# Two conditioned attention layers on 8 cores: 20 loads joined into 13, first conditioning weights moved to ACT's queue, new order and filling

**Trace summary.** One profiled execution on the slowest core, in us unless ns is written; L12 is line 12 of the kernel. 1 busy time (PEld: TensorE's weight loads), 2 busy tenths in 40 slices (PEclk: granted clock), 3 DMA queues, 4 the chain that ended last, 5 costly groups with the idle time before them and its releaser, 6 DMA issues.

```text
span 80.9 us, 2518 instructions; the slowest of 8 cores (77.4 to 80.9 us)
## 1 busy us (share of the span) xinstructions
PE 71.0 (88%) x982; PEld 53.9 (67%) x982; DVE 54.9 (68%) x168; ACT 42.3 (52%) x129; POOL 29.0 (36%) x76
## 2 busy tenths in 40 slices
PE   4977989999998499999698999999999999889900
PEld 4965943637556328848566898989898888867500
DVE  0330397399939524898678799979897994975320
ACT  0064009175275922329947654779372466999100
POOL 5563328079995600253027884000000034340000
PEclk9999999999999957999999999999999999999996
DMA  0969999999720000000000000000000000001240
GB/s 11 127 161 263 186 226 344 272 327 352 271 100 26 4 0 0 8 0 0 0 0 8 0 0 0 0 8 0 8 0 0 8 0 8 0 0 46 90 132 4
DMA packets 3118, 6.05 MB, mean 75 GB/s; under 512 B 793, under 2 KB 1689, under 8 KB 2850
## 3 DMA queue, kind: packets, MB, share of 16 engines
q1 hardware_dynamic: 2384, 4.31, 16.3%
q10 hardware_dynamic: 722, 1.58, 9.3%
HBM read 5.35 MB, written 0.52 MB: 73 GB/s over the span
## 4 chain that ended last, share of the span: by engine, by line
PE 44%; ACT 14%; DMA 12%; DVE 8%; POOL 6%; issue 6%; SPq 4%; POOLq 0%
DMA mask_col<-in_mask_by_key 12%; PE psum L384 9%; ACT h L906 8%; PE psum L376 6%; PE psum L556 5%; PE psum L524 5%; PE psum L395 4%; PE psum L370 3%; POOL x_all L876 3%; ACT k_e L927 3%; PE psum L467 3%; PE psum L572 3%; PE psum L545 2%; ACT h_tanh L977 2%; PE psum L480 2%
## 5 line engine op out<-in xcount | busy, mean ns | idle before, releaser
L906 ACT ACTIVATE h<-psum,film 128x64 f32<-128x64 f32 x32 | 10.3, 412 | 2.0 <-PE psum L370 1.9
L384 PE MATMUL psum<-x_t,wk_sb 128*128 128x128 f32 x64 | 9.8, 301 | 0.0
L376 PE MATMUL psum<-wo_sb,h_silu 128*128 128x256 f32 x32 | 8.5, 396 | 0.9 <-DVE h_silu L610 0.6
L897 ACT ACTIVATE x_t<-psum,cols 128x128 f32<-128x128 f32 x16 | 6.4, 451 | 5.1 <-PE psum L370 5.1
L376 PE MATMUL psum<-wqv_sb,x_t 128*128 128x512 f32 x16 | 9.1, 698 | 0.0
L384 PEld LDWEIGHTS psum<-x_t,wk_sb 128*128 128x128 f32 x64 | 8.6, 208 | 0.6 <-issue 0.2
L823 POOL TENSOR_TENSOR e_var<-e_mv,eps_col 128x1 f32<-128x1 f32 x4 | 0.8, 209 | 18.9 <-DVE e_mv L787 18.9
L376 PEld LDWEIGHTS psum<-wo_sb,h_silu 128*128 128x128 f32 x32 | 5.5, 189 | 2.6 <-DVE h_silu L610 1.1
L366 PE MATMUL psum<-ones_bf 99*128 99x128 bf16 x70 | 6.3, 232 | 0.4 <-issue 0.2
L366 PEld LDWEIGHTS psum<-ones_bf 99*128 99x128 bf16 x70 | 5.2, 105 | 1.9 <-issue 1.2
L959 ACT ACTIVATE probs<-scores 128x512 f32<-128x512 f32 x8 | 4.8, 634 | 2.7 <-DVE scores L771 2.7
(11 more groups left out here) (113 smaller groups left out, 152.1 us busy)
## 6 DMA issues: line engine op xcount, KB each, us to landing
film_w_sb<-in_film_w SPq DMA_DIRECT2D x2, 1024.0 KB, 15.7
wqv_sb<-in_wqv ACTq DMA_DIRECT2D x1, 512.0 KB, 7.3
row_bc<-in_rows ACTq DMA_DIRECT2D x2, 256.0 KB, 11.5
wqv_sb<-in_wqv SPq DMA_DIRECT2D x1, 512.0 KB, 15.1
out<-x_all SPq DMA_DIRECT2D x4, 128.0 KB, 2.3
x_all<-in_x SPq DMA_DIRECT2D x2, 128.0 KB, 4.9
wk_sb<-in_wk ACTq DMA_DIRECT2D x1, 256.0 KB, 4.3
x_all<-in_x SPq DMA_DIRECT2D x1, 256.0 KB, 8.7
```

The costliest lines, as they stand in the source:

```text
L376: mm = pe.matmul(dst, x_t[:, k, :], weights[:, k, :], start=(k == 0), stop=(k == HALVES - 1))
L384: mm = pe.matmul(dst[:, c], weights[:, k, c], x_t[:, k, :], start=(fresh and k == 0), stop=(k == HALVES - 1), skip_group_check=not fresh)
L897: ins = act.activation(x_t[:, t, half, :], ps[:, half * P:(half + 1) * P], ACT.Identity, bias=column(f"norm_bias{layer}", half), scale=col ...
L906: ins = act.activation(h[:, t, half, T * s:T * s + T], part(half, s), ACT.Identity, bias=film[layer][:, 1, half, n:n + 1], scale=film[laye ...
```

**Timings so far.**

| what | value |
|---|---|
| time, median of 3 (lowest, highest) | 83.19 us (81.99, 84.59) |
| profiled execution, its own time | 82.65 us |
| its span, slowest core (core 3) | 80.9 us |
| spans of the 8 cores | 77.4 to 80.9 us |
| mean granted TensorE clock by core | 0.946 to 0.998 |
| PE, DVE, ACT, POOL busy on core 3 | 88%, 68%, 52%, 36% of the span |
| DMA | 3118 packets, 6.05 MB |

**Reference program.**

```python
def layer0(x, emb, src_mask):                 # x (64, 64, 256), 16 heads of 16
    xn = layernorm(x); q, k, v = xn @ Wq + bq, xn @ Wk + bk, xn @ Wv + bv
    k, v = where(mask, -inf, k), where(mask, 0, v)
    q, k = softmax(q over a head's channels), softmax(k over tokens)
    y = q @ (k^T v)                           # per head
    scale, shift = split(silu(emb) @ film_W + film_b)     # emb (64, 512), film_W (512, 512)
    h = layernorm(y) * (1 + scale) + shift
    return x + silu(h) @ Wo + bo
def layer1(x, emb, src_mask):                 # the same frame, with softmax(q k^T + mask) v as attention
    ...
```

**Change tried.** Loads: the vectors `columns`, the second mask by key and the value bias of layer 1 become one load `small`; the rows of biases, broadcast over partitions before, are stored repeated and travel behind `wqv0` and `wo0`; the three weights of layer 1 are one load `w1`; x is loaded in two parts instead of three. Each partition of a joined load is one contiguous run. The first 1 MB of conditioning weights (`film_w0`) goes out on ScalarE behind `wo0`. The order, the banks and the filling are new; the operations are the same. The diff, cut (`BANK` and most of `START` left out):

```diff
     "pe": dict(
-        x_t0=(6, 17, 29, 42),
-        k0=(11, 25, 41, 61),
-        qv0=(21, 30, 43, 62),
-        cond=(80,),
-        qk_t=(63, 72, 79, 100),
-        att0=(88, 92, 97, 111),
+        x_t0=(6, 24, 30, 37),
+        k0=(11, 35, 42, 51),
+        qv0=(17, 38, 52, 53),
+        cond=(25,),
+        qk_t=(60, 72, 94, 99),
+        att0=(88, 91, 103, 108),
...
-        film0=(94,),
+        film0=(73,),
...
     "pool": dict(
-        x_bias=(33, 40, 47, 49),
-        k0_norm=(37, 56, 75, 89),
-        q0=(52, 59, 71, 85),
+        x_bias=(32, 39, 44, 48),
+        k0_norm=(56, 68, 77, 81),
+        q0=(46, 63, 84, 90),
...
-        bias_v1=(31, 32, 65, 67),
+        bias_v1=(10, 12, 14, 54),
...
 FILL = {
-    "k0": (5, 0, 0, 0),
-    "x_t0": (0, 5, 0, 0),
-    "y0": (0, 0, 0, 4),
-    "y_t0": (0, 0, 17, 0),
-    "out0": (3, 0, 2, 0),
-    "x_t1": (9, 0, 0, 0),
+    "k0": (5, 2, 0, 0),
+    "out0": (26, 0, 5, 0),
+    "x_t1": (15, 0, 0, 0),
+    "y1": (3, 0, 0, 0),
...
             sp.dma_start(x_all[:, 0, :], x[:, 0, :]).then_inc(x_in[0], 16)
-            sp.dma_start(cols[:, :], columns).then_inc(columns_in, 16)
-            sp.dma_start(x_all[:, 1, :], x[:, 1, :]).then_inc(x_in[1], 16)
-            sp.dma_start(x_all[:, 2:TILES, :], x[:, 2:TILES, :]).then_inc(x_in[2], 16)
+            sp.dma_start(small_sb[:, :], small).then_inc(small_in, 16)
+            sp.dma_start(x_all[:, 1:TILES, :], x[:, 1:TILES, :]).then_inc(x_in[1], 16)
             sp.dma_start(mask1_add[:, :], mask1).then_inc(mask1_in, 16)
             sp.dma_start(cond_sb[:, :], cond).then_inc(cond_in, 16)
-            sp.dma_start(mask1_col[:, :], mask1_by_key).then_inc(mask1_col_in, 16)
-            sp.dma_start(bv1_par[:, :], bias_v1_rows).then_inc(bv1_in, 16)
-            sp.dma_start(film_w[0][:, :, :], film_w0).then_inc(film_w_in[0], 16)
-            sp.dma_start(wk[1][:, :, :], wk1).then_inc(wk_in[1], 16)
-            sp.dma_start(wqv[1][:, :, :], wqv1).then_inc(wqv_in[1], 16)
+            sp.dma_start(w1_sb[:, :], w1).then_inc(w1_in, 16)
             sp.dma_start(film_w[1][:, :, :], film_w1).then_inc(film_w_in[1], 16)
-            sp.dma_start(wo[1][:, :, :], wo1).then_inc(wo_in[1], 16)
...
+            act.dma_start(wk0_sb[:, :], wk0).then_inc(wk0_in, 16)
             act.dma_start(mask0_i[:, :], mask0.rearrange("s n -> (s n)").unsqueeze(0)).then_inc(mask0_in, 16)
-            act.dma_start(wk[0][:, :, :], wk0).then_inc(wk_in[0], 16)
-            act.dma_start(wqv[0][:, :, :], wqv0).then_inc(wqv_in[0], 16)
-            act.dma_start(row_bc[:, 0:2, :], rows[0:2, :].partition_broadcast(P)).then_inc(rows_in, 16)
-            act.dma_start(wo[0][:, :, :], wo0).then_inc(wo_in[0], 16)
-            act.dma_start(row_bc[:, 2:4, :], rows[2:4, :].partition_broadcast(P)).then_inc(out_rows_in, 16)
+            act.dma_start(wqv0_sb[:, :], wqv0).then_inc(wqv0_in, 16)
+            act.dma_start(wo0_sb[:, :], wo0).then_inc(wo0_in, 16)
+            act.dma_start(film_w[0][:, :, :], film_w0).then_inc(film_w_in[0], 16)
```

More of the change, by code:

```diff
@@ L45 @@
 N_COLUMNS = sum(COLUMNS.values())
-ROWS = {"bq0": 0, "bv0": 1, "bo0": 2, "bo1": 3}
+WK_SIZE, WQV_SIZE, WO_SIZE = HALVES * D, HALVES * 2 * D, HALVES * D
+W1_SIZE = WK_SIZE + WQV_SIZE + WO_SIZE
 START = {
     "pe": dict(
-        x_t0=(6, 17, 29, 42),
-        k0=(11, 25, 41, 61),
-        qv0=(21, 30, 43, 62),
-        cond=(80,),
-        qk_t=(63, 72, 79, 100),
-        att0=(88, 92, 97, 111),
-        y0=(98, 99, 104, 122),
-        film0=(94,),
[L60 to L72, removed]
+        x_t0=(6, 24, 30, 37),
[4 more added lines that the diff above has]
+        att0=(88, 91, 103, 108),
+        y0=(97, 100, 110, 117),
+        film0=(73,),
+        film_t0=(104,),
+        y_t0=(122, 130, 147, 148),
+        out0=(144, 149, 168, 169),
+        x_t1=(160, 171, 188, 193),
+        k1=(173, 183, 201, 203),
+        q1=(172, 184, 204, 212),
+        film1=(111,),
+        scores=(196, 211, 223, 237),
+        film_t1=(124,),
+        v1=(197, 215, 217, 238),
+        probs_t=(226, 229, 248, 254),
+        y1=(234, 243, 259, 266),
+        y_t1=(264, 271, 282, 289),
         out1=(287, 290, 295, 300),
@@ L75 @@
     "dve": dict(
[L76 to L106, removed]
@@ L107 @@
-        y1_rec=(246, 249, 264, 272),
-        y1=(250, 251, 267, 274),
-        e_stats=(254, 255, 270, 277),
+        b_norm=(118, 128, 145, 146),
+        c_norm=(158, 170, 186, 191),
+        z_stats=(1, 13, 15, 19),
+        mask0=(2,),
+        z_norm=(4, 22, 27, 33),
+        cond_silu=(20,),
+        k0_max=(23, 55, 64, 69),
+        k0_shift=(29, 57, 67, 71),
+        k0_rec=(50, 65, 75, 79),
+        q0=(31, 58, 76, 82),
+        q0_max=(40, 61, 80, 87),
+        cond=(43,),
+        v0=(36, 62, 78, 85),
@@ new lines @@
+        mask1=(45,),
+        att0=(93, 96, 107, 115),
+        y0_rec=(101, 109, 125, 127),
+        y0=(102, 113, 129, 131),
+        b_stats=(106, 116, 133, 134),
+        b_mv=(112, 119, 135, 136),
+        film0=(121,),
+        silu0=(141, 143, 164, 167),
+        x1=(150, 155, 175, 178),
+        c_stats=(152, 157, 176, 181),
+        c_mv=(153, 159, 177, 182),
+        k1=(189, 192, 206, 209),
+        scores0_max=(202, 216, 231, 244),
+        scores0=(208, 220, 235, 246),
+        film1=(137,),
@@ L110 @@
+        scores1_max=(199, 218, 228, 242),
+        scores1=(205, 221, 232, 245),
+        v1=(214, 224, 227, 249),
+        y1_rec=(239, 251, 265, 272),
+        y1=(240, 255, 267, 274),
+        e_stats=(252, 257, 270, 277),
         e_mv=(256, 260, 273, 278),
-        e_norm=(262, 269, 279, 288),
-        silu1=(284, 285, 294, 298),
+        e_norm=(262, 269, 279, 286),
+        silu1=(284, 288, 294, 298),
         out=(291, 296, 299, 301),
@@ L115 @@
     "act": dict(
-        x_t0=(9, 19, 36, 54),
+        x_t0=(9, 28, 34, 47),
         cond=(16,),
[L118 to L130, removed]
+        k0_e=(41, 59, 70, 74),
+        q0_e=(49, 66, 89, 95),
+        qk_t=(83, 86, 98, 105),
+        film_row0=(92,),
+        film0=(126, 132, 151, 156),
+        tanh0=(139, 140, 161, 163),
+        x_t1=(166, 179, 198, 200),
+        q1=(185, 195, 213, 219),
+        film_row1=(120,),
+        probs0=(210, 222, 236, 250),
+        probs1=(207, 225, 241, 247),
+        probs_t=(230, 233, 253, 261),
+        film1=(268, 275, 285, 293),
         tanh1=(281, 283, 292, 297),
@@ L134 @@
         heads=(0,),
-        z_rstd=(3, 12, 20, 26),
+        z_rstd=(3, 18, 21, 26),
         masks=(5,),
         att0_sums=(8,),
-        x_bias=(33, 40, 47, 49),
-        k0_norm=(37, 56, 75, 89),
-        q0=(52, 59, 71, 85),
-        b_rstd=(116, 120, 134, 148),
+        x_bias=(32, 39, 44, 48),
+        k0_norm=(56, 68, 77, 81),
+        q0=(46, 63, 84, 90),
+        b_rstd=(114, 123, 138, 142),
         v1_ones=(7,),
-        c_rstd=(160, 164, 179, 185),
-        bias_v1=(31, 32, 65, 67),
-        x1_bias=(169, 175, 190, 193),
-        e_rstd=(259, 263, 276, 280),
+        c_rstd=(154, 165, 180, 187),
+        bias_v1=(10, 12, 14, 54),
+        x1_bias=(162, 174, 190, 194),
+        e_rstd=(258, 263, 276, 280),
     ),
@@ L151 @@
 BANK = {
[L152 to L174, removed]
+    "x_t0": (0, 3, 5, 7),
+    "k0": (1, 6, 3, 2),
+    "qv0": (2, 0, 5, 4),
+    "cond_t": (4,),
+    "qk_t": (1, 7, 4, 7),
+    "att0": (2, 5, 5, 0),
+    "y0": (0, 2, 5, 2),
+    "film0": (0,),
+    "film_t0": (4,),
+    "y_t0": (0, 7, 5, 6),
+    "out0": (4, 0, 3, 7),
+    "x_t1": (2, 1, 2, 3),
+    "k1": (5, 0, 6, 2),
+    "q1": (4, 6, 3, 6),
+    "film1": (7,),
+    "scores0": (4, 0, 6, 0),
+    "film_t1": (1,),
+    "scores1": (0, 4, 0, 6),
+    "v1": (7, 2, 3, 2),
+    "probs_t": (4, 2, 5, 0),
+    "y1": (4, 3, 2, 4),
+    "y_t1": (7, 6, 0, 2),
+    "out1": (1, 3, 7, 4),
 }
 FILL = {
-    "k0": (5, 0, 0, 0),
-    "x_t0": (0, 5, 0, 0),
-    "y0": (0, 0, 0, 4),
-    "y_t0": (0, 0, 17, 0),
-    "out0": (3, 0, 2, 0),
-    "x_t1": (9, 0, 0, 0),
+    "k0": (5, 2, 0, 0),
+    "out0": (26, 0, 5, 0),
+    "x_t1": (15, 0, 0, 0),
+    "y1": (3, 0, 0, 0),
     "probs_t": (0, 0, 2, 0),
@@ L197, in turn, with build @@
     return [t for t, start in enumerate(starts) if start == step]
-def build(nc, x, cond, mask0, mask1, mask1_by_key, wk0, wqv0, wo0, wk1, wqv1, wo1, film_w0, film_w1, columns, rows, bias_v1_rows, out):
+def build(nc, x, cond, mask0, mask1, small, wk0, wqv0, wo0, w1, film_w0, film_w1, out):
     with ExitStack() as ctx:
@@ L235, in y1_heads, with by_block @@
             return psum[:, BANK["y1"][t] + odd, 0:PAIRS * VB].rearrange("p (q c) -> p q c", c=VB)
-        wk, wqv, wo = ([sb(f"{n}{layer}_sb", [P, HALVES, width]) for layer in range(2)] for n, width in (("wk", D), ("wqv", 2 * D), ("wo", D)))
+        wk0_sb, wqv0_sb, wo0_sb, w1_sb = sb("wk0_sb", [P, WK_SIZE]), sb("wqv0_sb", [P, WQV_SIZE + 2 * D]), sb("wo0_sb", [P, WO_SIZE + 2 * D]), sb("w1_sb", [P, W1_SIZE])
+        def by_block(columns):
```

(77 more changed lines are left out.)

**Forecast.** TensorE, 88% busy, was taken to bound most of the kernel. Idle TensorE 1.4 us plus low clock 1.7 us, together 3.1, less about 1.2 for later weights, gave 1.9 us less: 81.3 us, range 78.6 to 84.2.

**After the run.** The kernel now needs 3.4% more time.

The changed kernel took 84.66 us (median of 4, 84.20 to 87.13) against 82.60 us before: 1.034 times as long, 95% interval 1.027 to 1.040. It is slower, and outside the forecast range. Comparisons leave out executions in which one die ran slower than the other; where too few were left (four of the experiments), no ratio is given and the profile is read, in two of them on the cores of the other die alone. By the two programs, 19 input loads became 12 (13 to 7 on SyncE, 6 to 5 on ScalarE), not 20 and 13 as the title has it.

The account below looks back on a forecast made before the run.

Parts of the forecast that it names:

- TensorE's gaps at 24 to 28 us and the low clock behind them go: End of layer 0's first part: removing GpSimd's wait for layer 1's value bias saves 1.4 us idle plus 1.7 us low clock.
- Later loads take back 1.2 us: Load time in front: layer 0's queries and values wait for 768 KB instead of 512 KB, costing about 1.2 us.
- The sum, 1.9 us: Whole kernel: 3.1 us from idle TensorE and low clock, less about 1.2 us for later weights, gives 81.3 us.
- the 1.7 us for the low clock: The 4 us after 24 to 28 us: granted clock of 0.57, so 43% of 4 us is won back.
- Reordering layer 1 and two dozen filling products change little: Layer 1: its new order and the added filling change little, as TensorE is dense there; no time entered in the sum.
- The way to the other side: Joined query-value weights land 3 us late or more, TensorE idles at low clock before them: about 85.2 us; slower given 0.18.

**Why the prediction was wrong.**

The forecast was 81.3 us, faster; measured were 84.66 us against 82.60 (ratio 1.034, 1.027 to 1.040).

**The main cause is layer 1's new order, banks and filling.** With layer 1's order, banks and filling put back in the changed kernel, all else changed, it took 82.20 us, ratio 0.995 (0.987 to 1.003): about 3.9 points came back, the whole loss and more. With layer 0's order put back instead, the kernel stayed at 1.030 (1.020 to 1.039). The loss arises between the first residual sum of layer 0 and the last output sum, 36.0 us before and 40.8 us after (medians over cores).

**How layer 1 loses it** shows on the cores that kept full clock from the first residual sum to the last output sum (us of that stretch, read from the timelines; joined loads in all rows; "nine products" are the filling that layer 1 got in addition):

| layer 0 | layer 1's order and banks | nine products | us | cores |
|---|---|---|---|---|
| as before | as before | no | 36.00 to 36.03 | 8 |
| new | as before | no | 37.34 to 37.35 | 4 |
| new | as before | yes | 37.98 to 38.29 | 4 |
| new | new | no | 37.87 to 38.13 | 6 |
| new | new | yes (the changed kernel) | 39.30 | 1 |
| as before | new | yes | 38.92 to 39.20 | 5 |

Behind the new layer 0, layer 1's order with its banks costs 0.5 to 0.8 us, the nine products cost 0.6 to 0.9 us, and both together 2.0 us. On the other seven cores of the changed kernel the clock falls to its lower level, and the stretch is 0.8 to 3.0 us longer still. Layer 0's new end costs 1.3 us of this stretch, but it brings the first residual sum 2.1 us sooner than the joined loads alone do (38.6 against 40.7 us in the median).

- The order: four products of q and k stand ahead of the first scores instead of three, and k1 of tile 3 and v1 of tile 0 besides ahead of the second. The first tile's score maxima come 11.65 us after the first residual sum for 9.75 before, the last tile's 12.77 us later still for 12.02. Part of the first is layer 0's new end: with the old layer 1 it stayed at 11.1 us at full clock, and with the old layer 0 at 12.4.
- The nine products move the matmul behind which TensorE pauses, the 948th, from inside a block of 18 filling products to just ahead of transposes that the last stage waits for. The pause is 0.95 to 1.50 us; ScalarE stood 1.15 us for these transposes, and TensorE then paused 0.96 us once more ahead of the next output products, for 0.32 us before the change. From the last score maximum to the last output sum it takes 14.9 us at full clock and 16.4 in the median, for 14.2 before. Without the nine products, in the same order, it was 13.6 to 13.8 us on the four cores of one die. With them and two filling products fewer in layer 0, the pause falls behind the transposes and it was 13.8 to 14.1 us at full clock; with them in the old order 14.9.
- The low clock came on 7 of 8 cores at 68 to 72 us. That the pause brings it on is not shown: with the last tile's scores moved forward, TensorE paused up to 0.80 us at the same place and no core fell to the low clock between there and the last output sum.

How the 3.9 points split in timed runs stays open: the nine products cost 1.2 points in the old order (1.007 against 0.995, on different chips), and of the new order without them no ratio was had (lowest 82.87 us, the kernel before 81.56). The banks were never put back apart from the order.

The steps of the prediction:
- *TensorE's gaps at 24 to 28 us and the low clock behind them go.* Right on the slowest core: busy 4.00 of 4.00 us, clock 1.00 to 32 us, conditioning products 1.00 us instead of 1.86.
- *Later loads take back 1.2 us, as the first query-value product starts 1 to 2 us later.* Right for the loads, not for the whole change. With the joined loads alone that product starts at 12.9 us in the median for 11.1 before and the first residual sum comes 2.0 us later, but the time was unchanged (ratio 1.000, 0.994 to 1.005), since the slowest core was no slower. In the changed kernel it starts at 11.0 us. Unforeseen was that the first tile of x itself comes later: its statistics ended at 3.7 us before and at 5.2 us after, in the median.
- *The sum, 1.9 us.* In the median core 0.7 us was won up to the first residual sum. TensorE's gaps at 24 to 28 us were there on all cores of before (busy 2.2 to 3.3 of 4 us), but the 1.7 us for the low clock had been read on the slowest; none of the other seven had it between 24 and 32 us.
- *Reordering layer 1 and two dozen filling products change little, as TensorE is dense there.* **This is the step that failed**: the term was put at nothing, and layer 1's order, banks and filling measured 3.9 points of the time: 2.0 us at full clock and up to 3.0 us more by the clock. The filling grew by eleven products in all, 70 to 81, not by two dozen. A dense TensorE says that its work fits; it does not say that any order of it is as good, nor that filling, which adds little work, leaves the pauses where they were.
- *The way to the other side: late weights and a low clock ahead of them, 85.2 us.* Its time is near by luck: its mechanism was not seen, as the clock fell at the end, and not for loads, and the 85.2 us was not added up from any row.
- Not in the sum at all: the stage behind the last output sum is 1.3 us shorter, which hid part of the loss (below).

The Trainium skill, "Runtime: NRT & Kernel Launch", Instruction fetch mechanics, says that an engine's instruction memory is refilled in blocks of 16 KiB and that crossing a block costs little, "mostly hidden". The traces agree on the block (one packet of 16 KB on an instruction queue, 1.07 us) and, if the pause is such a crossing, differ on the cost: 0.95 to 1.50 us of TensorE here. "TensorE: Matmul & The Clock Gate", What's actually happening, says that the clock has two levels, 1.2 and 2.4 GHz, chosen by how busy TensorE was; here TensorE was busy 6.71 of 8 us before and while it fell, with the pause in that window.

**What to carry to other kernels.**

Where one engine is dense, cut the span into stages at a few marks and compare each over all cores before a reordering is called neutral; look at what is moved ahead of the products on which the longest chain hangs. Count filling products as instructions too: they shift the places where the engine waits for its instruction stream, and such a place can be parked inside filling, while filling added right at the place runs behind the pause and costs its own time. Judge an order together with the loads that it was made for: the same order with the old loads was 12% slower than before.

**What was not expected of the hardware.**

- TensorE's pause is tied to a count of instructions: behind the 948th matmul in the changed kernel (0.95 us), in that with the old layer 1 and new filling (0.57 us) and in the changed kernel without the nine products (0.34 us, inside filling), whatever stands there. It is there on 61 of the 64 cores of the eight kernels that have layer 1's new order or its nine products, 0.2 to 1.5 us long, and TensorE goes on 1.2 to 1.6 us after an instruction packet of 16 KB has landed; the three cores without it had been at the low clock until 68.5 to 69.3 us. Core 3 of the kernel before has 0.24 us behind its 948th, inside filling too. That TensorE waits for instructions there is read from this; the profile names no cause.
- The last store takes 3.1 or 1.8 us. Before, an instruction packet falls into it; after, it comes earlier. DMA queues from 73 us to the end, core 2 of before, then from 76.5 us to the end, core 1 of after (packets, MB, share; issue to landing in the last line):

```profile
q1 hardware_dynamic: 288, 0.26, 18.1%
q8 instruction: 1, 0.02, 2.0%
...
out<-x_all SPq DMA_DIRECT2D x1, 128.0 KB, 3.1
```

```profile
q1 hardware_dynamic: 288, 0.26, 26.1%
...
out<-x_all SPq DMA_DIRECT2D x1, 128.0 KB, 1.8
```

The span behind the last output sum was 3.4 to 3.9 us on all cores of the kernel before and of that with the joined loads alone, and 2.2 to 2.7 us in all the others, so this gives 1.3 us. That the packet delays the store is read from where it falls; no run tested it.
- Identical kernels' cores differ by up to 3.7 us at the first residual sum (37.6 to 41.3 us before), and by at most 0.03 us in each of the three stages behind it: stages show a tenth of a microsecond where spans hide one.
